# Transformer layer pair on eight cores: transposes placed inside pieces of projection work, fill work and fp4 units dealt to other heads, last down block tile by tile, first loads reordered

## The diff under test

- Transposes of a finished block are no longer a piece of their own ahead of the queue: they are put after matmul 8 (or 4 to 12) of the piece that is running, into the other bank. Pieces name their bank and the last holder of it.
- Q and K of head 1 move out of stage A into the fill of head 0. Two blocks each of Q and K of head 15 move from the fill of head 14 to that of head 15, ahead of its r pieces. The first score block of each qq waits for its own Q piece.
- fp4 units: heads 1 to 14 do 6 each, heads 0 and 15 none (before 5 or 6 in each head). Their number is still 84.
- The first x tile is loaded in quarters; the first loads of WV, WQK0 and WQK1 wait for later x tiles than before; bias_block(0) is issued ahead of the weight loads, and BAL3 has its own semaphore.
- The last down block (tq 3, dg 3) goes tile by tile: all four parts of WD are resident (two more buffers, WDX), and root and output of a tile follow that tile.

```diff
...
             if tt >= 4:
                 b, n = tt // 4 - 1, tt % 4
-                self.put(self.aitems[tt], "qk"[n % 2], n // 2, b)
+                if n < 2:
+                    self.put(self.aitems[tt], "qk"[n % 2], n // 2, b)
         self.put(self.aitems[NT], "v", 0, NT - 1)
-        for n in range(4):
+        for n in range(2):
             self.put(self.aitems[NT], "qk"[n % 2], n // 2, 3)
         self.attention()
 
-    def put(self, where, kind, a, b):
-        ii = len(self.items)
-        self.items.append((kind, a, b))
-        where.append(ii)
+    def begin(self, kind, a, b, bank):
+        return [kind, a, b, bank, self.holder[bank], None]
+    def end(self, it):
+        kind, a, b, bank = it[:4]
+        ii = it[5] = self.holder[bank] = len(self.items)
+        self.items.append(it)
         if kind == "v":
             self.vlast[a] = ii
         elif kind == "t":
             self.titem[4 * a + b] = ii
         elif kind != "r":
-            self.qklast[a] = ii
+            self.qklast[a] = self.qkitem[a, b] = ii
         return ii
+    def put(self, where, kind, a, b):
+        where.append(self.end(self.begin(kind, a, b, self.turn)))
+        self.turn = 1 - self.turn
 
     def head_fill(self, h):
         if h == NH - 1:
-            return [("r", 0, tt) for tt in range(NT)]
-        qk = [(k, h + 1, b) for b in range(4) for k in "qk"] if 2 <= h + 1 < NH else []
+            return [(k, h, b) for b in (2, 3) for k in "qk"] + [("r", 0, tt) for tt in range(NT)]
+        qk = [(k, h + 1, b) for b in range(4 if h + 1 < NH - 1 else 2) for k in "qk"] if 2 <= h + 1 < NH else []
+        if h == 0:
+            qk = [(k, 1, b) for b in range(4) for k in "qk"]
         p = h // 2 + 1
         vv = [("v", p, 8 * (h % 2) + n) for n in range(8)] if p < NH // 2 else []
         return qk + vv if h % 2 == 0 else vv + qk
...
+        def transposes(st):
+            it = self.begin("t", due[0] // 4, due[0] % 4, self.turn)
+            self.fill[st].extend((it, m) for m in range(4))
+            self.done[st].append(self.end(it))
+            due.pop()
         for st, (h, qq, kt, _) in enumerate(STEPS):
             if qq == 0 and kt == 0:
                 queue = self.head_fill(h)
                 cost, total = 0.0, sum(ITEM_US[k] for k, _, _ in queue)
-            if kt == TSTEP and (h, qq) != (0, 0):
-                qb = 4 * h + qq - 1
-                queue.insert(0, ("t", qb // 4, qb % 4))
+            if kt == 2 and (h, qq) != (0, 0):
+                due.append(4 * h + qq - 1)
             n = st - self.stepof[(h, 0, 0)]
             goal = total * (n + 1) / 40
-            while cur is not None or (queue and (cost < goal or queue[0][0] == "t")):
+            while cur is not None or (queue and cost < goal):
                 if cur is None:
                     kind, a, b = queue.pop(0)
-                    cur = [self.put([], kind, a, b), 0, kind]
-                if cur[2] != "t" and cost >= goal and n < 39:
+                    cur = [self.begin(kind, a, b, self.turn), 0]
+                    self.turn = 1 - self.turn
+                if cost >= goal and n < 39:
                     break
                 self.fill[st].append((cur[0], cur[1]))
                 cur[1] += 1
-                if cur[2] != "t":
-                    cost += ITEM_US[cur[2]] / 16
-                if cur[1] == ITEM_N[cur[2]]:
-                    self.done[st].append(cur[0])
+                cost += ITEM_US[cur[0][0]] / 16
+                if due and (cur[1] == 8 or kt >= 4 * qq + 3 and 4 <= cur[1] <= 12):
+                    transposes(st)
+                if cur[1] == 16:
+                    self.done[st].append(self.end(cur[0]))
                     cur = None
+            if due and cur is None and (not queue or kt == 4 * qq + 3):
+                transposes(st)
+                self.turn = 1 - self.turn
         self.flush = []
         self.put(self.flush, "t", NH - 1, 3)
 
-TSTEP = 3
 PLAN = Plan()
 NI = len(PLAN.items)
 KB1 = 1024
...
+    WDX = [at(f"WDX{i}", [128, DNT], BF16, offset=R0 + 32 * KB1 * i) for i in range(2)]
...
+        g.wait_ge(kb.sem("xq_1"), 16)
         kb.inc(g.dma_start(out=WV[:], in_=ins["wv"][0]), "wvl", 16)
-        g.wait_ge(kb.sem("xl_1"), 16)
+        g.wait_ge(kb.sem("xl_2"), 16)
         kb.inc(g.dma_start(out=WQK[0][:], in_=ins["wqk"][0]), "wql_0", 16)
-        g.wait_ge(kb.sem("xl_3"), 16)
+        g.wait_ge(kb.sem("xl_2"), 48)
         kb.inc(g.dma_start(out=WQK[1][:], in_=ins["wqk"][1]), "wql_1", 16)
...
         for tt in range(NT):
+            if tt == 0:
+                for q in range(4):
+                    kb.inc(sync.dma_start(out=XT[0][:, q * 512:(q + 1) * 512],
+                                          in_=ins["x"][0:128, q * 512:(q + 1) * 512]), f"xq_{q}", 16)
+                continue
...
+        bias_block(0)
         for n in range(4, NWS):
             c_load(g, n)
-        bias_block(0)
-        kb.inc(g.dma_start(out=BAL3[:], in_=ins["ballT"][:, 3 * 512:]), "ball", 16)
+        kb.inc(g.dma_start(out=BAL3[:], in_=ins["ballT"][:, 3 * 512:]), "bal3", 16)
...
-        def item_mm(ii, m):
-            kind, a, b = PLAN.items[ii]
-            bank = p_j[ii % 2]
+        def item_mm(it, m):
+            kind, a, b, bk, prev, _ = it
+            bank = p_j[bk]
             if m == 0:
-                if ii >= 2:
-                    t.wait_ge(kb.sem("pje"), ii - 1)
+                kb.w(t, "pje", prev + 1)
...
-            if kt == 0 and qq == 0:
-                t.wait_ge(kb.sem("pje"), PLAN.qklast[h] + 1)
+            if kt == 0:
+                t.wait_ge(kb.sem("pje"), PLAN.qkitem[h, qq] + 1)
...
-                t.wait_ge(kb.sem("ball"), 32)
+                t.wait_ge(kb.sem("ball"), 16)
                 t.wait_ge(kb.sem("mdg"), 2)
+            if k == 48:
+                t.wait_ge(kb.sem("bal3"), 16)
...
             for ii in PLAN.done[st]:
                 item_evac(ii)
+        s.wait_ge(kb.sem("gl"), 1)
+        kb.inc(s.activation(GT[2][:], GT[1][:], AF.Exp), "gx", 1)
         for ii in PLAN.flush:
             item_evac(ii)
-        s.wait_ge(kb.sem("gl"), 1)
-        kb.inc(s.activation(GT[2][:], GT[1][:], AF.Exp), "gx", 1)
...
-                dq.vec(v, (1, 2, 2 + (h % 4 == 0), 0)[qq])
+                dq.vec(v, (1, 2, 3, 0)[qq] if 0 < h < NH - 1 else 0)
...
             for di in range(16 * tq, 16 * tq + 16):
+                if di >= 62:
+                    sync.wait_ge(kb.sem("p6u"), 132 if di == 62 else 176)
+                    kb.inc(sync.dma_start(out=WDX[di - 62][:], in_=scr["wdn"].ap()[3, di % 4]), "wdx", 16)
+                    continue
...
-            for dg in range(4):
+            for dg in range(4 if tq < 3 else 3):
...
+        t.wait_ge(kb.sem("wdx"), 32)
+        for i in range(2):
+            t.wait_ge(kb.sem(f"wdl_{i}"), 16 * 31)
+        for ti in range(4):
+            t.wait_ge(kb.sem("ye"), 16 * 3 + 4 + ti + 1)
+            for kq in range(4):
+                w = WD[kq] if kq < 2 else WDX[kq - 2]
+                for ch in range(11):
+                    kc = 11 * kq + ch
+                    i = t.matmul(BK[4 + ti], HQ[:, kc * 512 + ti * 128:kc * 512 + (ti + 1) * 128],
+                                 w[:, ch * 512:(ch + 1) * 512], start=(kc == 0), stop=(kc == NGC - 1))
+            kb.inc(i, "dn", 1)
     @block.scalar
     def _(s):
         def root(tq, ti):
...
                 for ti in range(4):
-                    s.wait_ge(kb.sem("dn"), 4 * (16 * tq + 4 * dg + 3) + ti + 1)
+                    s.wait_ge(kb.sem("dn"), 4 * (16 * tq + 4 * dg + 3 * (tq < 3 or dg < 3)) + ti + 1)
                     if tq > 0 and dg == 0:
                         s.wait_ge(kb.sem(f"os_{ti}"), 64 * tq)
                     bank = BK[(dg % 2) * 4 + ti]
...
                 if tq > 0:
                     v.wait_ge(kb.sem("sq"), 4 * (tq - 1) + ti + 1)
                 kb.inc(v.reduce_sum(SY[:, ti:ti + 1], SS[:, 4 * ti:4 * ti + 4], axis=AX.X), "sy", 1)
-                if tq == 3 and ti >= 1:
-                    for o in range(44 + 4 * ti, 48 + 4 * ti):
+                if tq == 3:
+                    for o in range(48 + 4 * ti, 52 + 4 * ti):
                         out_block(o)
-        for o in range(60, 64):
-            out_block(o)
 
...
```

More of the change, by code:

```diff
@@ L295, in __init__ @@
     def __init__(self):
-        self.items = []
+        self.items, self.holder, self.turn = [], [-1, -1], 0
         self.aitems = [[] for _ in range(NT + 1)]
+        self.qkitem = {}
         self.vlast, self.qklast, self.headend, self.titem = {}, {}, {}, {}
@@ L335, in attention @@
         self.done = [[] for _ in range(NST + LAG)]
-        queue, cost, total, cur = [], 0.0, 1.0, None
+        queue, cost, total, cur, due = [], 0.0, 1.0, None, []
+        def transposes(st):
[3 more added lines that the diff above has]
+            due.pop()
         for st, (h, qq, kt, _) in enumerate(STEPS):
@@ L510, in _ @@
             kb.inc(g.memset(tile[:], val), "inim", 1)
```

(26 more changed lines are left out.)

## What the kernel has to compute

```python
xn = layernorm(x)
# layer 0: causal attention (16 heads of 128) beside a linear layer with rank-16 LoRA experts, top 2 of 8
q, k, v = split(xn @ w_project.T)
att = softmax(where(causal, -1e9, q @ k.T / sqrt(128)))
x = x + (att @ v) @ w_out.T + (xn @ base_w.T + base_b) + 2.0 * lora_top2(xn)
# layer 1: gated linear scan beside an MLP with fp4 weights
xn = layernorm(x)
z = xn * (rms_w / sqrt(mean(xn * xn) + eps))
a, b, d = sigmoid(z @ A_w.T + A_b), z @ B_w.T, sigmoid(z @ D_w.T)
c = silu(z @ Ca_w.T) * (z @ Cb_w.T)
h = scan(h * a + d * b)                      # over the sequence
attn = (c * h) @ out_w.T + out_b + xn
gate, up = split(xn @ dequant_fp4(gate_up).T)  # 2 x 5632 rows, a scale for each 128 inputs
y = (silu(gate) * up) @ dequant_fp4(down).T
out = x + attn + y / sqrt(mean(y * y) + eps)
```

## Where the time went without the edit

| what | before |
|---|---|
| times of 3 runs | 4745.53, 5136.2, 5366.28 us |
| profiled execution, its own time | 4745.85 us |
| span of its slowest core | 4744.3 us |
| TensorE matmul busy | 4621.8 us (97%) |
| VectorE busy, ScalarE busy | 1401.7 us, 1119.6 us |
| first and last matmul start of stage A | 23.5 us, about 136 us |
| last score matmul of attention | 1080.7 us |
| wait of TensorE for BAL<-ballT | 4.8 us |
| one fp4 unit on VectorE | about 4.7 us |
| last matmul of the down projection ends | about 4728 us |
| last four output passes of VectorE (L1449) | start at 4735.82 us, 2.74 us |
| granted clock of the 8 cores | 0.996 to 0.997 |

### Profiler output for the unedited kernel

How to read it: one execution, slowest core, us unless ns; L and a number is a source line. 1 busy time by engine, 2 the same in 40 slices (tenths; PEclk the granted TensorE clock), 3 DMA queues, 4 the chain that set the end, 5 groups by cost and what they waited for, 6 DMA issues and landing times.

```text
span 4744.3 us, 68930 instructions; the slowest of 8 cores (4736.3 to 4744.3 us)
## 1 busy us (share of the span) xinstructions
PE 4621.8 (97%) x24912; PEld 2301.4 (49%) x24912; DVE 1401.7 (30%) x3790; ACT 1119.6 (24%) x1823; POOL 313.2 (7%) x418
## 2 busy tenths in 40 slices
PE   7899999999999999999999999999999999999998
PEld 5566666654445544444444444444444444444443
DVE  4555555562115433333333321010110011001100
ACT  5555555561004311111111121001100110011001
POOL 0000000002221100000000141000000000001000
PEclk9999999999999999999999999999999999999999
DMA  6433333345446733433343575334653465346444
GB/s 174 109 85 98 90 96 85 99 106 115 115 106 199 167 76 60 83 75 67 70 78 76 152 195 180 147 149 152 210 192 143 154 218 185 124 172 214 156 165 155
DMA packets 216633, 627.46 MB, mean 132 GB/s; under 512 B 20336, under 2 KB 130064, under 8 KB 191216
## 3 DMA queue, kind: packets, MB, share of 16 engines
q1 hardware_dynamic: 183456, 485.55, 30.6%
q0 software_dynamic: 32272, 129.11, 15.4%
q10 hardware_dynamic: 576, 8.39, 0.5%
HBM read 588.40 MB, written 127.93 MB: 151 GB/s over the span
## 4 chain that ended last, share of the span: by engine, by line
PE 94%; DMA 2%; DVE 1%; issue 1%; ACT 1%; POOL 0%; DVEq 0%; SPq 0%; ACTq 0%; POOLq 0%
PE p_big L1152 16%; PE p_big L1379 13%; PE p_big L741 9%; PE p_m L1152 8%; PE p_big L1397 6%; PE p_m L1379 6%; PE p_big L730 4%; PE p_m L1397 3%; PE p_tr L1379 3%; PE p_st L1379 3%; PE p_big L1273 3%; PE p_big L835 2%; PE p_big L824 2%; PE p_big L770 2%; PE p_m L1273 2%; PE p_tr L1397 2%
## 5 line engine op out<-in xcount | busy, mean ns | idle before, releaser
L1152 PE MATMUL p_big<-Z,WS 128*128 128x512 bf16 x3424 | 748.3, 379 | 0.0
L1379 PE MATMUL p_big<-XB,WG 128*128 128x512 bf16 x2816 | 615.0, 379 | 0.0
L741 PE MATMUL p_big<-XN,WQK 128*128 128x512 bf16 x2048 | 513.5, 380 | 20.5 <-ACT QT L902 19.1
L1152 PEld LDWEIGHTS p_big<-Z,WS 128*128 128x128 bf16 x3424 | 334.9, 98 | 403.0
L934 ACT ACTIVATE EB<-p_big,CEXPB 128x512 bf16<-128x512 f32 (+3 forms) x640 | 399.4, 625 | 395.0 <-PE p_big L770 391.2
L1379 PEld LDWEIGHTS p_big<-XB,WG 128*128 128x128 bf16 x2816 | 275.5, 98 | 332.2
L1152 PE MATMUL p_m<-Z,WS 128*128 128x512 bf16 x1696 | 374.7, 379 | 0.0
L1417 ACT ACTIVATE SG<-p_big 128x512 bf16<-128x512 f32 x176 | 105.2, 598 | 1038.7 <-PE p_big L1379 1038.7
L1379 PE MATMUL p_m<-XB,WG 128*128 128x512 bf16 x1408 | 311.1, 379 | 0.0
L1456 DVE SCALAR_TENSOR_TENSOR HQ<-p_m,SG 128x512 bf16<-128x512 f32 x88 | 60.9, 692 | 832.6 <-PE p_m L1379 832.6
L1397 PE MATMUL p_big<-WD,HQ 128*128 128x512 bf16 x1408 | 305.2, 379 | 0.0
(11 more groups left out here) (203 smaller groups left out, 4787.7 us busy)
## 6 DMA issues: line engine op xcount, KB each, us to landing
WG<-s_wgu SPq DMA_DIRECT2D x86, 2048.0 KB, 8.0
WD<-s_wdn SPq DMA_DIRECT2D x64, 1408.0 KB, 6.1
s_wgu<-dqB_out SPq DMA_DIRECT2D x168, 256.0 KB, 2.2
WS<-ws POOLq DMA_DIRECT2D x80, 512.0 KB, 6.9
s_wdn<-dqE_out SPq DMA_DIRECT2D x88, 256.0 KB, 2.9
XT<-x SPq DMA_DIRECT2D x16, 1024.0 KB, 14.4
WQK<-wqk POOLq DMA_DIRECT2D x16, 1024.0 KB, 9.2
WS<-cw POOLq DMA_DIRECT2D x32, 512.0 KB, 11.8
```

What stands on the lines that cost most here:

```text
L741: i = t.matmul(bank, WQK[a % 2][:, m * 256 + o:m * 256 + o + 128], XN0[:, m * T + b * 512:m * T + (b + 1) * 512], start=(m == 0), stop=(m ...
L1152: i = t.matmul(BK[f % 6], WS[slot_e(e)][:, c * 128:(c + 1) * 128], Z[:, c * T + o:c * T + o + 512], start=(c == 0), stop=(c == NCH - 1))
L1379: i = t.matmul(BK[4 * up + n], WG[li % 3][:, c * 512 + n * 128:c * 512 + (n + 1) * 128], XB[tq % 2][:, c * 512:(c + 1) * 512], start=(c == ...
```

## Forecast, written ahead of the run

TensorE was taken to bound the kernel, busy for 4621.8 of 4744.3 us. The sum was 4745.5 - 40 - 4.8 - 7 - 5.5 + 16.5 = about 4705 us, range 4680 to 4735.

## On the chip

The edit saved 0.88% of the run time.

The changed kernel takes 0.9912 of the time before, 95% interval 0.9891 to 0.9933, so it is 32 to 52 us faster. The profiled execution took 4707.81 us, against 4745.85 us before; the best of six runs took 4706.09 us, against 4745.53 us. In many executions of either kernel the cores of a die ran at a lower granted clock, and the medians of all runs (5008.93 and 5136.47 us) mostly tell how many those were; every comparison here uses the others.

What follows compares the result with a forecast made beforehand.

Steps and rivals of the forecast that it cites:

- 40 in attention: Attention and the 10 us before: 43 of 54.5 us of TensorE idle time go, new short waits give about 3 back.
- one wait after it: After attention: the wait of TensorE for BAL, 4.8 us, goes.
- the start: Kernel start: x quarters and later WQK1 help, but x tiles and VectorE's statistics set the pace longer; net gain about 7 us.
- earlier output: Last down block: output tile by tile saves two passes of 2.74 us, about 5.5 us.
- a stall at the end: Last down block: WD loads queue behind dg 2; 4.3 MB take about 14.5 us, plus 2 us for a lower clock.
- only idle time can move: Whole kernel: TensorE's work stays as it is, so only its 122.5 us of idle time can move.
- the masks: Attention, mostly heads 0 and 15: without fp4 units there and with fuller fill, about 11 of 16.3 us of EB waits go.
- The rival: Attention, in the transposes-alone test: fuller head 0 and moved fp4 units give most; attention shrinks under 20 us, kernel 4725 us or more.
- the gain from the transposes: Attention: transposes in the middle of a piece give back some 32 of 34.9 us of waits for QT and VT.
- new short waits: Attention: waits that the change itself brings give about 3 us of the gain back.

## Review

### Why the total was right and three of its steps were not

The forecast was 4705 us, from 4745.5 us less 40 in attention, less 4.8 for one wait after it, less 7 at the start, less 5.5 for earlier output, plus 16.5 for a stall at the end. The runs compared took 4706.1 and 4707.8 us, a ratio of 0.9912 (0.9891 to 0.9933), and the mean span of the cores fell by 40.8 us, from 4739.5 to 4698.7.

**That the total fits is luck.** Set beside the stages, attention gave 50.1 us where the sum had 40, and the start lost 3.9 us where the sum had a gain of 7. These two misses, 10.1 and 10.9 us, cancel. The stage behind attention gave 6.8 us against 4.8, and the end lost 11.5 against 11. Three steps failed: that only idle time can move, the masks, and the start.

**The main cause is the placing of the transposes.** Projection pieces of 16 matmuls and groups of 4 transposes share two banks that ScalarE empties. A group of its own between two pieces lasts so short that TensorE came to the next bank before it was empty, 55 times, for 34.9 us in all on core 5 (19.1 for QT, 15.8 for VT). The kernel before with the transposes moved into the middle of pieces, and nothing else of the change, had none of these waits; its attention took 903.6 instead of 942.3 us in the mean of the cores, 38.7 us less, and its time was 0.9922 (0.9902 to 0.9941) of that before. The rival, that the fuller head 0 and the moved fp4 units did it, is out, since this kernel has neither. All the other parts together added 1.2 us to the mean span (4699.9 to 4698.7), but as the sum of larger ones: 11.4 us more out of attention and 5.8 out of the stage behind it, against losses of 3.7 us at the start, 0.6 in the out projection and 11.7 at the end.

**The step that only TensorE's idle time can move failed, and with it the size of this term.** The prediction held the busy time of 4621.8 us for fixed and put the gain from the transposes at 32 us, less 3 for new short waits. But busy time fell too, by 9.8 us within attention on core 5 with the transposes alone (879.74 to 869.96 us), as a matmul ahead of a wait is recorded with 0.379 us where in a running row it adds 0.216. So the waits for QT, VT, KT and the router's pieces cost 48.6 us, from start to start, and not the 38.7 us of their idle time. The prediction had also left out those for KT and the router's pieces (1.4 and 2.4 us of idle time). The new waits of the transposes came to 8.3 us by the same count, where it had 3.

**The step on the masks failed.** It said that 11 of 16.3 us of waits for the masked EB go, since they fall mostly in heads 0 and 15, where steps are short and VectorE is inside fp4 units. That reading was right, and those waits went: 7.8 us in head 0 and 4.3 in head 15, in the mean of the cores. But the same change took half the fill from head 14 and gave it six units, three of them in a row, so its steps became the short ones: its waits rose from 0.6 to 9.9 us. Those of heads 1 to 13 rose from 2.8 to 7.7 us. In all they went from 15.5 up to 17.6 us. With all of head 15's Q and K put back into head 14, attention was 9.0 us shorter (910.9 against 919.9 us in the mean) and the span 8.1 us; with the units dealt as before instead, attention was 10.1 us and the span 7.9 us shorter on the four cores that can be compared. So these two parts of the change cost about 8 us as combined.

**A gain was not seen.** In 8 heads of the kernel before the first score matmul waited 0.8 us for the last K piece, 6.2 us in all. In the changed kernel it waits for the Q piece of its own block, and these waits are gone; with the transposes alone they stayed. No run has this edit alone. The changed kernel with the Q and K of head 1 in stage A again spent 895.5 us in attention, 8.1 less than the kernel with the transposes alone; head 0, now without units, gave 11.1 of that, heads 1 to 13 gave 3.9, where the new waits for EB ate part of the 6.2 us, and heads 14 and 15 took 6.8 back.

**The step on the start failed.** It said 7 us net. The first matmul does come 8 us earlier on core 5, at 15.3 us; the first x tile in quarters and the new places of the weight loads came together, and no run tells them apart. But with the work of head 1 left in stage A, the first score matmul came at 132.6 us against 133.8, so only 1.2 us was left. In both, the DMA engines are full from 16 to 54 us (share 1.00 before, 1.01 in that run), and the reading is that an order cannot make the sum of the tiles and weights land sooner; no run took bytes away, so this is argued and not shown. Loading V's weights later also brought a new wait for them, 1.5 us in the mean. Then the move: with 27.7 us of matmuls gone, stage A ended 22.6 us earlier (132.6 against 110.0). Tiles without Q or K pieces have 2.65 us of TensorE work (0.9 of transposes, 1.75 of V), but VectorE starts its statistics of a tile every 4.3 us, and TensorE waits 1.4 us for XNB at them; after 54 us it idles for 7.2 of 55 us, where it had been busy throughout. Attention took the work in 3.3 us less than it is long (24.4 us more for 27.7 us of matmuls), nearly all of it in head 0, whose idle time fell from 2.3 to 0.4 us. Together the move cost 1.8 us, and the new order of the loads and the move together lost 0.6 us (the 3.9 us of above less the 3.3 that attention got back).

**The terms of the end held.** Output that follows each tile was put at 5.5 us, and with the extra weights loaded in time the end was 49.7 us long against 55.4, so 5.7 us. The stall was put at 14.5 us and 2 us for the clock. The loads of three parts of WD are issued together when the block ahead ends, since on SyncE's queue the two extra ones stand behind the wait for that end; their buffers had been free long enough for the variant that loaded them ahead of the second down block. TensorE waited 13.3 to 15.2 us on the eight cores, and then on core 0 the first 22 matmuls took 6.55 us instead of 4.75, at a granted clock of 0.57 for the first 5 us. The whole cost 17.2 us (66.9 against 49.7 us), where the sum had 16.5. The Trainium skill states, in the page "DMA: Bandwidth & Descriptors", section "Anatomy of one DMA — SWDGE (gpsimd) path", that DMA engines do not wait on semaphores, and that any such wait is on the issuing sequencer. Here the issuing engine is SyncE, and the trace agrees: the two loads were issued 0.4 us after the one ahead of them (4641.81 against 4641.40 us) and not sooner.

**The wait for BAL, 4.8 us on core 5 and 4.4 in the mean, went as forecast**, and the stage from the last score matmul to the scan layer got 6.8 us shorter in the mean. With the units dealt as before the wait stayed away, so it is not the moved units that took it; the earlier issue of the load and its own semaphore are left, which no run has alone. Of the other 2.4 us the cause stays open.

**The slowest core gained less than the mean**, 38.0 us (4744.3 to 4706.3). On core 0, now the slowest, the out projection of the scan layer took 226.1 instead of 221.0 us, with 4.4 us of waits for FR that no other core had. It came back on the same core in one of the six variants (224.4 us). What causes it stays open.

### What to carry to other kernels

When short and long pieces of work take turns on two buffers, the short one can leave the engine that empties them no time, as here: put the short work in the middle of a long piece, into the other buffer, and check in the waits that those for the emptying engine are gone. Price many short waits of TensorE from start to start and not by idle time alone: here 60 of them cost 48.6 us against 38.7 us. An early load helps only if its issue is early: on a queue that also holds waits, place the issue before the first wait that it does not need. When fill is moved from one stage to another, look for the side work (here the fp4 units) that leaned on it, and ask for both stages what paces them once the work is gone. Check a forecast stage by stage even if its total fits.

### What the runs showed of the hardware

In the stall at the end, 13.3 us without work, TensorE's granted clock stood at 0.64, and at 0.57 for the 5 us behind it, where matmuls of 512 columns came 0.43 us apart (4655.01, 4655.44, 4655.86, 4656.29 us by their weight loads), that is at 1.2 GHz of the two levels; from 4659 us on they came 0.216 us apart, at 2.4 GHz, with a granted clock of 1.00. The first 22 matmuls took 1.8 us more than the next 22. The Trainium skill, page "TensorE: Matmul & The Clock Gate", section "Wait — 56ns, not 53.3ns?", gives 426.7 ns and 215.7 ns between starts at these levels, and this trace agrees.

Three loads of 1408 KB issued together had all landed 13.2 us after the first issue (4641.40 to 4654.63), where one alone took 6.1 us at the median. The DMA engines moved 333 GB/s in the stall, against 141 GB/s in the 41 us ahead of it.

A matmul of 512 columns is recorded with 0.379 us but follows the one before it in 0.216 us. So TensorE's busy time holds up to 0.163 us for each wait, and it fell by 9.8 us on core 5 when 60 waits went and 17 shorter ones came, with the number of matmuls unchanged.
